# Linear attention in a decoder kernel: value and output weights folded into one product, keys multiplied by the context itself

**Trace summary.** One profiled execution on the slowest core, in us unless ns is written; L12 is line 12 of the kernel. 1 busy time (PEld: TensorE's weight loads), 2 busy tenths in 40 slices (PEclk: granted clock), 3 DMA queues, 4 the chain that ended last, 5 costly groups with the idle time before them and its releaser, 6 DMA issues. The chain is left out here.

```text
span 4012.2 us, 53332 instructions
## 1 busy us (share of the span) xinstructions
PE 3845.0 (96%) x20072; PEld 2236.0 (56%) x20072; DVE 2496.0 (62%) x4200; ACT 1413.2 (35%) x2537; POOL 771.1 (19%) x734
## 2 busy tenths in 40 slices
PE   8999999999999899999999999899999999999998
PEld 3444445554466577775677764455555555555564
DVE  0889965552257555557758558877767565655563
ACT  2988845552233211111114424211111133333232
POOL 1111111221101444436220101122112110000000
PEclk9999999999999999999999989999999999999999
DMA  5111121101110433311010022100010011111110
GB/s 194 53 40 53 50 75 35 32 30 61 42 38 23 177 136 105 123 41 77 1 71 1 1 109 63 62 22 22 21 43 22 16 55 37 37 37 38 42 37 24
DMA packets 133975, 215.54 MB, mean 54 GB/s; under 512 B 42576, under 2 KB 95056, under 8 KB 123104
## 3 DMA queue, kind: packets, MB, share of 16 engines
q1 hardware_dynamic: 133728, 212.19, 15.1%
HBM read 168.12 MB, written 44.04 MB: 53 GB/s over the span
## 5 line engine op out<-in xcount | busy, mean ns | idle before, releaser
L1345 PE MATMUL l3a_po<-l3a_wo,l3a_cT 128*128 128x512 f32 x512 | 229.5, 596 | 1.2 <-ACT l3a_cT L1546 1.2
L1345 PEld LDWEIGHTS l3a_po<-l3a_wo,l3a_cT 128*128 128x128 f32 x512 | 95.6, 190 | 119.9 <-issue 115.5
L851 DVE TENSOR_TENSOR x<-x,l1x_po 128x512 f32<-128x512 f32 (+1 forms) x154 | 88.3, 581 | 86.7 <-PE l1x_po L642 86.0
L1126 POOL TENSOR_TENSOR l3x_ws<-l3x_wq 128x256 f32<-128x256 f32 x16 | 13.5, 841 | 579.2 <-DMA l3x_wo<-in_L_xattn_Wo 378.6
L2849 POOL TENSOR_TENSOR l0x_q<-l0x_q,l0x_qi 128x512 f32<-128x512 f32 x64 | 65.4, 1044 | 298.3 <-DVE l0x_qi L3138 298.3
L1229 PE MATMUL l3x_pj<-kvT,l3x_ws 128*128 128x512 f32 x256 | 120.4, 602 | 2.3 <-DVE l3x_qT L1676 2.2
L1229 PE MATMUL l3a_pj<-kvT,l3a_ws 128*128 128x512 f32 x256 | 120.7, 605 | 1.6 <-DVE l3a_raw L1676 0.8
L1345 PE MATMUL l3x_po<-l3x_wo,l3x_cT 128*128 128x512 f32 x256 | 115.3, 593 | 0.7 <-ACT l3x_cT L1546 0.7
L1345 PE MATMUL l3x_pc<-l3x_wo,l3x_cT 128*128 128x512 f32 x256 | 115.2, 593 | 0.0
L2388 DVE TENSOR_SCALAR_CACHE_REDUCE l0a_keep<-l0a_keep,l0a_scalars 128x1376 uint16<-128x1376 uint16 x64 | 105.4, 1646 | 3.6 <-DVE l0a_scalars L2394 1.5
L1643 DVE TENSOR_TENSOR l3a_part<-l3a_raw,l3a_sinq 64x512 f32<-64x512 f32 x128 | 102.2, 799 | 4.0
(11 more groups left out here) (667 smaller groups left out, 9221.0 us busy)
## 6 DMA issues: line engine op xcount, KB each, us to landing
l1x_kb<-l1x_keys SPq DMA_DIRECT2D x32, 512.0 KB, 4.7
l1x_vb<-l1x_values SPq DMA_DIRECT2D x32, 512.0 KB, 3.4
l1x_keys<-l0a_kv SPq DMA_DIRECT2D x40, 256.0 KB, 2.0
fill_wk<-in_L_xattn_Wk SPq DMA_DIRECT2D x8, 1024.0 KB, 6.1
kvT<-in_L_xattn_Wv SPq DMA_DIRECT2D x8, 1024.0 KB, 5.6
l1x_values<-l0a_kv SPq DMA_DIRECT2D x32, 256.0 KB, 2.3
l1x_wq<-in_L_xattn_Wq SPq DMA_DIRECT2D x8, 1024.0 KB, 5.1
l1x_sbias<-in_L_xattn_bias SPq DMA_DIRECT2D x8, 1024.0 KB, 7.2
```

What stands on the lines that cost most here:

```text
L851: nc.vector.tensor_tensor(dst, dst, src, ALU.add).then_inc(added, 1)
L1345: mm = pe.matmul(outs[t % 2][:, :], cT[:, h, t * P:(t + 1) * P], wo[:, u, h, :], start=h == 0, stop=h == GH - 1)
```

**Timings so far.**

| engine | busy us over the span | share |
|---|---|---|
| PE | 3845.0 | 96% |
| DVE | 2496.0 | 62% |
| ACT | 1413.2 | 35% |
| POOL | 771.1 | 19% |

**Task.**

```python
HEADS = 8
DIM_HEAD = 64
...
q = jnp.einsum('oc,bcn->bon', Wq, x)
kv = jnp.einsum('oc,bcn->bon', Wkv, context)
k, v = jnp.split(kv, 2, axis=1)
...
q = jax.nn.softmax(split_heads(q), axis=-2) * scale
k = jax.nn.softmax(split_heads(k), axis=-1)
v = split_heads(v)
ctx = jnp.einsum('bhdn,bhen->bhde', k, v)
out = jnp.einsum('bhde,bhdn->bhen', ctx, q)
b, h, e, n = out.shape
out = out.reshape(b, h * e, n)
out = jnp.einsum('oc,bcn->bon', Wout, out) + b_out[None, :, None]
mean = jnp.mean(out, axis=1, keepdims=True)
var = jnp.var(out, axis=1, keepdims=True)
return (out - mean) * jax.lax.rsqrt(var + 1e-05) * g
```

**Modification.** The values are no longer computed. A head's value weights and output weights are multiplied once, ahead of the loop (`folded_weights`, kept in `w2`). `context` multiplies the turned keys by the columns of the context, which lie turned in `kvT` already: 64 columns for each half of a tile, the two halves in alternate instructions into two halves of the partitions, with 128 key numbers each. `contexts` copies the result whole instead of by its diagonal blocks, and `projected` multiplies it by `w2`, sixteen products of 64 by 64 into two banks, which `mixers` scales in two instructions in place of one. Keys and queries have a pair of banks each. Three fillers a tile remain, each cut into two parts that are laid at other places in the tile (`LAID`). The spins ahead of the loop go. Declarations, semaphores and loads that follow from this are left out of the diff below.

```diff
-BEFORE, WITHIN = KC + 1, {(0, 1): 0, (2, 1): 1, (3, 1): 2}
+BEFORE, WITHIN, LAID = KC + 1, 3, ((0, 0), (0, 1), (1, 0), (2, 0))
...
-        wv = st.sb("wv", [P, XHID])
+        wv = st.sb("wv", [P, XP, P])
+        w2 = st.sb("w2", [P, 2, XP, S])
...
-        v = st.sb("v", [P, 2, 2, KC, XHID])
-        cd = st.sb("cd", [P, 2, XP, P])
+        gT = st.sb("gT", [P, XHID])
-        pc = st.ps("pc", [P, 2, 2, P])
+        pc = st.ps("pc", [P, XHID])
...
@@ -2885,9 +2884,9 @@
                     if c == 0:
                         pe.wait_ge(cx_loaded[u], 8 * (n + 2 - u))
                     if begun(n, c):
-                        pe.wait_ge(q_shifted, KC * n + c + 1)
+                        pe.wait_ge(k_exped, 8 * n + 2 * c + 1)
                     for b in range(2):
-                        mm = pe.matmul(pj[:, c % 2, b, :], wk[rows(b), c * P:(c + 1) * P], cx[rows(b), u, :],
+                        mm = pe.matmul(pj[:, 0, b, :], wk[rows(b), c * P:(c + 1) * P], cx[rows(b), u, :],
                                   start=True, stop=True)
                     mm.then_inc(k_ready, 1)
 
@@ -2895,18 +2894,20 @@
                     if c == 0:
                         pe.wait_ge(f.normed, n + 2)
                     if begun(n, c):
-                        pe.wait_ge(v_copied, KC * n + c + 1)
+                        pe.wait_ge(q_shifted, KC * n + c + 1)
                     for b in range(2):
-                        mm = pe.matmul(pj[:, (c + 1) % 2, b, :], f.xn[rows(b), c * P:(c + 1) * P], wq[rows(b), :],
+                        mm = pe.matmul(pj[:, 1, b, :], f.xn[rows(b), c * P:(c + 1) * P], wq[rows(b), :],
                                   start=True, stop=True)
                     mm.then_inc(q_ready, 1)
 
-                def values(n, u, c):
-                    pe.wait_ge(k_exped, 8 * n + 2 * c + 3)
-                    for b in range(2):
-                        mm = pe.matmul(pj[:, c % 2, b, :], cx[rows(b), u, c * P:(c + 1) * P], wv[rows(b), :],
-                                  start=True, stop=True)
-                    mm.then_inc(v_ready, 1)
+                def folded_weights():
+
+                    for h in range(XH):
+                        r = h % 2
+                        bank = pm if r else pc
+                        mm = pe.matmul(bank[:, (h // 2) * S:(h // 2 + 1) * S], wv[rows(r), h // 2, :], wo[rows(r), h // 2, :],
+                                       start=True, stop=True)
+                    mm.then_inc(w2_ready, 1)
 
                 def turn(n, u, c, i):
                     b = i % 2
@@ -2921,16 +2922,17 @@
                         mm = pe.transpose(f.pt[:, j * P:(j + 1) * P], src[:, j * P:(j + 1) * P], m.ident[:, :])
                     mm.then_inc(turned, 1)
 
-                def context(n, u, c):
+                def context(n, c):
 
                     pe.wait_ge(turn_copied, 16 * n + 4 * c + 3)
-                    if c == 0:
-                        pe.wait_ge(v_copied, KC * n + KC + 1)
-                    if c % 2 == 0:
-                        pe.wait_ge(c_copied, 2 * n + c // 2 + 1)
-                    for b in range(2):
-                        for j in range(KC):
-                            mm = pe.matmul(pc[:, b, c % 2, :], v[:, u, b, j, c * P:(c + 1) * P], kT[:, b, j, c * P:(c + 1) * P],
+                    if n == 0 and c == 0:
+                        pe.wait_ge(w2_copied, 3)
+                    if c == 2:
+                        pe.wait_ge(c_copied, 2 * n + 2)
+                    cols = slice(c * P, (c + 1) * P)
+                    for j in range(KC):
+                        for b in range(2):
+                            mm = pe.matmul(pc[rows(b), cols], m.kvT[:, j, 0, n * P + b * S:n * P + (b + 1) * S], kT[:, b, j, cols],
                                            start=j == 0, stop=j == KC - 1)
                     if c % 2:
                         mm.then_inc(c_ready, 1)
@@ -2939,10 +2941,11 @@
 
                     pe.wait_ge(c_copied, 2 * n + 3)
                     pe.wait_ge(yr_ready, n + 1)
-                    for b in range(2):
-                        for h in range(XP):
-                            mm = pe.matmul(pm[:, (b * XP + h) * S:(b * XP + h + 1) * S], cd[:, b, h, :], wo[:, h, :],
-                                           start=True, stop=True)
+                    for h in range(XH):
+                        for b in range(2):
+                            bank = pc if b else pm
+                            mm = pe.matmul(bank[rows(h % 2), (h // 2) * S:(h // 2 + 1) * S], gT[rows(b), h * S:(h + 1) * S],
+                                           w2[rows(b), h % 2, h // 2, :], start=True, stop=True)
                     mm.then_inc(m_ready, 1)
 
                 def attend(n):
...
@@ -2964,9 +2967,8 @@
                     pe.wait_ge(ysq_ready, n + 2)
                     pe.matmul(pm[:, :], mean[:, :], ysq[:, :], start=True, stop=True).then_inc(var_ready, 1)
 
-                def filled(n, c, r):
-                    if (c, r) in WITHIN:
-                        fill.unit(pe, within(n) + WITHIN[c, r])
+                def filled(n, i, part):
+                    fill.unit(pe, within(n) + i, 2 * part, 2 * part + 2)
 
                 def body(n, u):
                     for c in range(KC):
@@ -2976,29 +2978,27 @@
                         turn(n, u, c, 1)
                         if c == 0 and not first(n):
                             means(n - 1)
-                        filled(n, c, 0)
+                        if c == KC - 1:
+                            filled(n, 1, 1)
                         if not last(n):
                             queries(n + 1, 1 - u, c)
                         turn(n, u, c, 2)
-                        context(n, u, c)
+                        context(n, c)
                         if c == 1 and not first(n):
                             variances(n - 1)
                         turn(n, u, c, 3)
-                        if not last(n):
-                            values(n + 1, 1 - u, c)
-                        if c == KC - 1:
-                            projected(n)
-                        filled(n, c, 1)
+                        filled(n, *LAID[c])
+                    projected(n)
+                    filled(n, 2, 1)
                     attend(n)
 
                 fill.unit(pe, HELD)
                 fill.unit(pe, HELD + 1)
                 pe.wait_ge(loaded, 96)
+                folded_weights()
                 for c in range(KC):
                     keys(0, 0, c)
                     queries(0, 0, c)
-                    spin(pe, m, f.pt, 8)
-                    values(0, 0, c)
                     if c < BEFORE - 2:
                         fill.unit(pe, HELD + 2 + c)
                 over(pe, body)
@@ -3023,16 +3023,12 @@
                     if c == 0 and b == 0:
                         act.wait_ge(kinv_ready, n + 1)
                     act.wait_ge(kmax_ready, KC * n + c + 2)
-                    nc.scalar.activation(ke[:, b, c, :], pj[:, c % 2, b, :], ACT.Exp, bias=knm[:, c, b:b + 1],
+                    nc.scalar.activation(ke[:, b, c, :], pj[:, 0, b, :], ACT.Exp, bias=knm[:, c, b:b + 1],
                                          accum_out=ksum[:, b, c:c + 1]).then_inc(k_exped, 1)
 
                 def exp_query(n, u, c):
                     act.wait_ge(q_shifted, KC * n + c + 2)
                     nc.scalar.activation(q[:, u, :, c, :], q[:, u, :, c, :], ACT.Exp).then_inc(q_exped, 1)
-
-                def value(n, u, c):
-                    act.wait_ge(v_ready, KC * n + c + 2)
-                    nc.scalar.copy(v[:, u, :, c, :], pj[:, c % 2, :, :]).then_inc(v_copied, 1)
 
                 def turn(n, c, i):
                     act.wait_ge(turned, 16 * n + 4 * c + i + 2)
...
-                            value(n + 1, 1 - u, c)
...
@@ -3085,8 +3080,10 @@
                 for c in range(KC):
                     for b in range(2):
                         exp_key(0, c, b)
-                    value(0, 0, c)
                     exp_query(0, 0, c)
+                act.wait_ge(w2_ready, 2)
+                for r, bank in enumerate((pc, pm)):
+                    nc.scalar.copy(w2[:, r].rearrange("p h s -> p (h s)"), bank[:, 0:XP * S]).then_inc(w2_copied, 1)
                 act.wait_ge(loaded, 96)
                 over(act, body)
                 biased(T - 1)
...
@@ -3113,7 +3109,7 @@
                     dve.wait_ge(k_ready, KC * n + c + 2)
                     if c == 0:
                         dve.wait_ge(k_exped, 8 * n + 1)
-                    nc.vector.tensor_reduce(knm[:, c, :], pj[:, c % 2, :, :], AX, ALU.max).then_inc(link, chain.next())
+                    nc.vector.tensor_reduce(knm[:, c, :], pj[:, 0, :, :], AX, ALU.max).then_inc(link, chain.next())
                     dve.wait_ge(link, chain.behind)
                     nc.vector.tensor_scalar(knm[:, c, :], knm[:, c, :], -1.0, None, ALU.mult).then_inc(kmax_ready, 1)
 
@@ -3121,7 +3117,7 @@
 
```

(56 more changed lines are left out.)

**After the run.** New time over old: 0.9781, so faster.

The kernel now takes 3929.8 us in the median of four runs (3926.24 to 3933.22), against 4016.73 us before, also of four: a ratio of 0.9781, with a 95% interval from 0.9767 to 0.9795.

The account below looks back on a forecast made before the run. TensorE, with almost no free time in the linear-attention stage, was taken as the bound. Net 5.5 us a tile gave 38 us over seven tiles, plus 3 in the last and 7 before the loop: 48 us, so 3970 us, range 3948 to 3996.

Parts of the forecast that it names:

- The value products: In the linear-attention loop: taking them off TensorE's path saves 1.13 us a chunk, four chunks a tile, so 4.5 us.
- The context: In each loop chunk: 64-column products on alternating halves overlap, about 1.0 us instead of 1.95, saving 3.6 us a tile.
- for turns that now wait for ScalarE in full: In each loop tile: turn, copy, turn is a round trip over one bank, so 2 us come off the 7.5 gained.
- The cuts of the fillers: In each loop tile: cutting three fillers in two costs about 0.2 us a cut, 0.6 us a tile.
- The projection keeps its size: In each loop tile: by estimate, more but smaller products take the same time, so no gain was counted.
- The eighth tile: The loop's last tile, which has no values: a gain of 3 us.
- Ahead of the loop: Four chunks lose a 2.05 us spin and a value product; VectorE sets the pace: 9 us less 2 for folding weights.
- case for a slower kernel: In loop tiles: turns wait 0.5 us longer at 16 places, TensorE 1.5 for VectorE's scaling; about 4034 us; slower: 0.03.

**Why the prediction went the right way and fell short.**

The prediction said faster, by 48 us, to 3948 to 3996 us. The measured time was 3929.8 us against 4016.7. The main cause was the predicted one: TensorE's products fill the stage almost without a gap, and the change took products out of its order. One tile of the loop went from 47.75 to 38.80 us; of these 8.95 us the value products are 4.24, the context 3.06 and the projection 1.26. The sum came out too low; its terms one by one:

- **The value products, predicted 4.5 us a tile: right.** They took 4.24 us. With them put back as dead work the kernel took 3961.2 us, 31 us more than the 3929.8 of the new one, and with ScalarE's copy of them as well 3956.8; a loop tile took 43.46 us with the copy and without it. So this gain is TensorE's time, and in the new order of work the copy costs nothing.
- **The context, predicted 3.6 us a tile: near.** It lost 3.06 us. The reason given, that 64-column products on different halves overlap, carries 1.95 of them: with the halves one after the other, the same products took 1.51 us a chunk instead of 1.02, and the kernel 3948.0 us. The Trainium skill, TensorEngine Tiling (Array Packing), section Key Properties, says that different tiles can load weights and multiply in parallel; this trace agrees where neighbouring instructions alternate, 1.02 us against 1.51.
- **Two us a tile taken off "for turns that now wait for ScalarE in full": the step that failed.** TensorE's idle time before the turns fell from 1.2 to 0.3 us a tile, and keys and turns together went from 14.22 to 13.51 us. The prediction saw that turn, copy, turn is a round trip over one bank, but missed two things. The first is what the diff lays into it: three fillers cut in two put half a filler, 1.9 us, into every chunk and around the projection. With the fillers whole at their old places a tile took 1.49 us more, with 0.67 us of wait for ScalarE's copy behind the chunk without a filler and 0.72 us at the projection for VectorE's copy of the context; the kernel took 3945.3 us. The second is that the change also took a wait away. Even with the fillers whole, keys and turns took 15.23 us, 1.0 more than before and not 2, and the turns' waits for ScalarE were 1.0 us a tile: before the change the second turn of the third chunk waited 0.90 us behind ScalarE's copy of the values and its exponentials of the queries, and that wait is gone in every run of the new kernel. Whether the copy alone made it wasn't tried. Over seven tiles the discount of 2 us is 14 us of the shortfall.
- **The cuts of the fillers, predicted to cost 0.6 us a tile: 0.2.** The 0.6 was an estimate that rests on no row; the fillers went from 10.65 to 10.87 us a tile.
- **"The projection keeps its size": wrong.** It went from 1.88 to 0.62 us a tile, 1.26 x 8 = 10 us. Its sixteen products of 64 by 64 take turns on the halves of the partitions that they read and write, and each four instructions start within 0.02 us. That the order makes this overlap wasn't tried for the projection.
- **The eighth tile, predicted 3 us, gave 5.5.** Context and projection are 4.3 of it, by what they lost in a tile of the loop; the prediction had left the projection out here too.
- **Ahead of the loop, predicted 7 us, gained 12.5, of which the first tile took back most of the spins' part.** With the spins, eight idle products a chunk, put back, the stage was only 1.8 us longer and the kernel took 3932.6 us, a difference within the spread of the runs. Without them TensorE came early, idled 2.55 and 1.55 us, and ran part of the first tile at the lower of its two clocks, 1.2 instead of 2.4 GHz: 0.89 granted over the tile, 45.29 us, where with spins it was 1.00 and 39.64 us. The prediction had VectorE set the pace ahead of the loop. TensorE went its own pace there, 5.5 us a chunk; VectorE, which needed 5.69 us for the second chunk and 5.95 for the third, fell behind, and the wait came in the first tile.
- **Outside the stage, predicted nothing.** The stage gave 73.9 us. The rest of the 87 lies in other stages, whose instructions are the same. A second profile of the kernel before took 4003.4 us and lacked one long stretch at low clock that the first one had in a later stage (232.6 against 243.5 us there). Against that run, one of the quickest of the old kernel, the gain is 73.6 us, the stage's own. Why the old kernel's median loses the rest stays open; it is no merit of the change that any run shows.

The prediction's case for a slower kernel, waits of 9.5 us a tile against 7.5 gained, didn't come about: the half fillers cover the turns' round trips, and between the projection and its use half a filler, 1.8 us, was enough, as VectorE's second scaling ended 0.9 us before that use (618.40 and 619.28 us in the first tile's end).

**What to carry to other kernels.**

Where one engine's rows follow each other end to start, a product that is taken out is worth its time from start to next start, and the copy of its result on an engine with slack is worth nothing as long as other work of the first engine stands behind the product (4.24 us a tile against 0). Where none did, in the kernel before, a wait of 0.90 us stood behind that copy. Before taking a discount for waits, look at which work the diff lays between a producer and its reader: independent work cut into smaller pieces and spread over the waits was worth 1.5 us a tile here. Alternate small products that write different halves of the partitions; the order of two loops alone was 1.95 us a tile, and 14.6 us of the stage.

**What the runs showed of the hardware.**

Spins that keep TensorE busy ahead of a loop cost 7.8 us and saved 5.7 in the first tile: with them TensorE idled 2.4 us there at a granted clock of 1.00, without them 4.1 us at 0.89, and at 0.89 to 0.93 in all five profiles without spins. Sixteen 64 by 64 products (32 instructions) took 0.62 us to the next start, where eight of 128 by 128 by 64 columns (16 instructions) took 1.88. And a stage with the same instructions took 232.6 or 243.5 us in two executions of the same kernel, at a granted clock of 0.98 or 0.92.
